# Gated graph layer: finishing each row block inside the edge loop, up to three blocks behind

### Which function is being tuned?

```python
def _L1_gnn_ref(x, src, dst, ...):
    Wh = x @ W_w + W_b
    Uh = x @ U_w + U_b
    Vh = x @ V_w + V_b
    sigma = jax.nn.sigmoid((Wh * attn_l)[src] + (Wh * attn_r)[dst])
    sum_sigma_h = jax.ops.segment_sum(Vh[src] * sigma, dst, num_segments=N)
    sum_sigma = jax.ops.segment_sum(sigma, dst, num_segments=N)
    h = Uh + sum_sigma_h / (sum_sigma + 1e-06)
    mu = jnp.mean(h, axis=-1, keepdims=True)
    var = jnp.mean((h - mu) ** 2, axis=-1, keepdims=True)
    h = jax.nn.relu((h - mu) / jnp.sqrt(var + 1e-06) * gamma + beta)
    return h

def _L1_ffn_ref(x, W1, b1, Wg, bg, Wd, bd):
    H = jax.nn.gelu(x @ W1 + b1, approximate=False)      # 256 -> 1024
    probs = jax.nn.softmax(H @ Wg + bg, axis=-1)         # 8 experts
    assign = jnp.argmax(probs, axis=-1)
    # out[row] = probs[row, e] * (H[row] @ Wd[e] + bd[e]) for e = assign[row]

x = x + _L1_gnn_ref(_layernorm(x), src, dst, ...)
x = x + _L1_ffn_ref(_layernorm(x), ...)
```

### What was edited?

Each engine now walks through the 225 groups and 27 further steps; behind the work of a step stand the pieces of a finished block's tail that fall due, for up to three blocks at different distances: division, residual, both norms, transposes, W1 product, Gelu, gate logits. The bias of the first product enters as three bf16 rows through TensorE. The normalized rows go to DRAM and come back in one load of the routing stage. To make room in SBUF and PSUM the gather ring has 8 slots in place of 10, and the PSUM banks of the turned one-hots and of the sums are single. The old stage stays for edge lists of the other kind and is passed by here; the expert weights are now loaded in the routing stage.

```diff
-RING = 10
+RING = 8
...
-        total = [sb(f"total{k}", [P, 2 * D]) for k in range(2)]
-        p_oT = [ps(f"p_oT{k}", [ST, 1024], BF16) for k in range(2)]; p_b = ps("p_b", [P, H, D]); p_s = ps("p_s", [P, H, D])
-        p_sg = [ps(f"p_sg{k}", [P, 2 * D]) for k in range(2)]
+        total = sb("total", [P, 2 * D]); h = total[:, 0:D]; den = total[:, D:2 * D]; U = [sb(f"U{k}", [P, D]) for k in range(2)]
+        gam = sb("gam", [P, D]); bet = sb("bet", [P, D]); w1 = sb("w1", [P, KC, F]); wgt = sb("wg", [P, FC, NE]); bg = sb("bg", [P, NE])
+        b1S = sb("b1S", [ST, F], BF16); onesS = sb("onesS", [ST, P], BF16)
...
+        xn = [sb(f"xn{k}", [P, D]) for k in range(2)]; xT = sb("xT", [P, KC * P]); HT = sb("HT", [P, F])
+        b1 = HT[0:1, :]; b1m = total[0:1, :].bitcast(BF16)
+        p_tt = ps("p_tt", [P, 512]); p_oT = p_tt[0:ST, 0:H * P // 2].bitcast(BF16); p_tl = p_tt[:, 256:512]; p_b = ps("p_b", [P, H, D]); p_s = ps("p_s", [P, H, D])
+        p_sg = ps("p_sg", [P, 2 * D]); p_h = ps("p_h", [P, F])
...
+        def each_step(group, tail):
+
+            for g in range(NG4 + 3 * QC):
+                if g < NG4:
+                    group(g)
+                b, i = divmod(g, QC)
+                for back in (3, 2, 1):
+                    if 0 <= b - back < NB:
+                        tail(b - back, i + (back - 1) * QC)
 
         with nc.Block() as block:
             @block.sync
             def _(sp):
                 with when_even(C, sp, 1):
+                    sp.dma_start(b1, A["fb1"].rearrange("(a f) -> a f", a=1)).then_inc(s_b1, 16)
+                    sp.dma_start(gam[:, :], A["gamma"].partition_broadcast(P)).then_inc(s_w, 16)
+                    sp.dma_start(bet[:, :], A["beta"].partition_broadcast(P)).then_inc(s_w, 16)
+                    sp.dma_start(w1[:, :, :], A["fW1"].rearrange("(c p) f -> p c f", p=P)).then_inc(s_w, 16)
+                    sp.dma_start(wgt[:, :, :], A["fWg"].rearrange("(c p) e -> p c e", p=P)).then_inc(s_w, 16)
+                    sp.dma_start(bg[:, :], A["fbg"].partition_broadcast(P)).then_inc(s_w, 16)
+
+                    def load_u(b):
+                        sp.dma_start(U[b % 2][:, :], C.u_d[b * P:(b + 1) * P, :]).then_inc(s_u[b % 2], 16)
+
+                    load_u(0)
+                    load_u(1)
                     for b in range(NB):
-                        sp.wait_ge(s_tot, 2 * b + 2)
-                        sp.dma_start(C.agg_d[b * P:(b + 1) * P, :], total[b % 2][:, :]).then_inc(s_totd[b % 2], 16)
+                        if b + 2 < NB:
+                            sp.wait_ge(s_ur, b + 1)
+                            load_u(b + 2)
+                        sp.wait_ge(s_xn, b + 1)
+                        sp.dma_start(C.xf_d[b * P:(b + 1) * P, :], xn[b % 2][:, :]).then_inc(s_xfd[b % 2], 16)
                     for k in range(2):
-                        sp.wait_ge(s_totd[k], 16 * ((NB + 1 - k) // 2))
+                        sp.wait_ge(s_xfd[k], 16 * ((NB + 1 - k) // 2))
...
+                    def tail(b, i):
+                        x = C.X[:, b * D:(b + 1) * D]
+                        if i == 1:
+                            v.wait_ge(s_tot, 2 * b + 2)
+                            nc.vector.reciprocal(den, den).then_inc(s_d, 1)
+                            v.wait_ge(s_d, 4 * b + 1)
+                            nc.vector.tensor_tensor(h, h, den, ALU.mult).then_inc(s_d, 1)
+                            v.wait_ge(s_u[b % 2], 16 * (b // 2 + 1))
+                            v.wait_ge(s_d, 4 * b + 2)
+                            nc.vector.tensor_tensor(h, h, U[b % 2][:, :], ALU.add).then_inc(s_ur, 1)
+                            v.wait_ge(s_ur, b + 1)
+                            nc.vector.bn_stats(st[:, :], h).then_inc(s_d, 1)
+                            v.wait_ge(s_d, 4 * b + 3)
+                            nc.vector.bn_aggr(mv[:, :], st[:, :]).then_inc(s_d, 1)
+                            v.wait_ge(s_d, 4 * b + 4)
+                            nc.vector.tensor_scalar(rstd[:, :], mv[:, 1:2], 1e-6, None, ALU.add).then_inc(s_var, 1)
+                        if i == 3:
+                            if b == 0:
+                                v.wait_ge(s_w, 80)
+                            v.wait_ge(s_std, b + 1)
+                            nc.vector.reciprocal(rstd[:, :], rstd[:, :]).then_inc(s_q, 1)
+                            nc.vector.scalar_tensor_tensor(out=h, in0=h, scalar=mv[:, 0:1], in1=gam[:, :], op0=ALU.subtract, op1=ALU.mult).then_inc(s_q, 1)
+                            v.wait_ge(s_q, 6 * b + 2)
+                            nc.vector.scalar_tensor_tensor(out=h, in0=h, scalar=rstd[:, 0:1], in1=bet[:, :], op0=ALU.mult, op1=ALU.add).then_inc(s_q, 1)
+                            v.wait_ge(s_q, 6 * b + 3)
+                            nc.vector.scalar_tensor_tensor(out=x, in0=h, scalar=0.0, in1=x, op0=ALU.max, op1=ALU.add).then_inc(s_q, 1)
+                            v.wait_ge(s_q, 6 * b + 4)
+                            nc.vector.bn_stats(st2[:, :], x).then_inc(s_q, 1)
+                            v.wait_ge(s_q, 6 * b + 5)
+                            if b >= 1:
+                                v.wait_ge(s_xn, b)
+                            nc.vector.bn_aggr(mv2[:, :], st2[:, :]).then_inc(s_q, 1)
+                            v.wait_ge(s_q, 6 * b + 6)
+                            nc.vector.tensor_scalar(rstd2[:, :], mv2[:, 1:2], 1e-5, None, ALU.add).then_inc(s_var2, 1)
+                        if i == QC + 3:
+                            v.wait_ge(s_std2, b + 1)
+                            nc.vector.reciprocal(rstd2[:, :], rstd2[:, :]).then_inc(s_n, 1)
+                            v.wait_ge(s_n, b + 1)
+                            if b >= 2:
+                                v.wait_ge(s_xfd[b % 2], 16 * (b // 2))
+                                v.wait_ge(s_t2, b - 1)
+                            nc.vector.tensor_scalar(xn[b % 2][:, :], x, mv2[:, 0:1], rstd2[:, 0:1], ALU.subtract, ALU.mult).then_inc(s_xn, 1)
+                        if i == 2 * QC + 5:
+                            v.wait_ge(s_l, b + 1)
+                            nc.vector.tensor_tensor(C.lg[:, b, :], p_h[:, 0:NE], bg[:, :], ALU.add).then_inc(s_lg, 1)
+
+                    one_hot(0)
+                    one_hot(1)
+                    nc.vector.memset(onesS[:, :], 1.0).then_inc(s_bs, 1)
+                    nc.vector.memset(b1S[:, :], 0.0).then_inc(s_bs, 1)
+                    v.wait_ge(s_b1, 16)
+                    v.wait_ge(s_bs, 2)
+                    nc.vector.tensor_copy(b1S[0:1, :], b1).then_inc(s_bs, 1)
+                    v.wait_ge(s_bs, 3)
+                    nc.vector.tensor_tensor(b1, b1, b1S[0:1, :], ALU.subtract).then_inc(s_bs, 1)
+                    v.wait_ge(s_bs, 4)
+                    nc.vector.tensor_copy(b1m, b1).then_inc(s_bs, 1)
+                    nc.vector.tensor_copy(b1S[QP:QP + 1, :], b1).then_inc(s_bs, 1)
+                    v.wait_ge(s_bs, 6)
+                    nc.vector.tensor_tensor(b1, b1, b1m, ALU.subtract).then_inc(s_bs, 1)
+                    v.wait_ge(s_bs, 7)
+                    nc.vector.tensor_copy(b1S[2 * QP:2 * QP + 1, :], b1).then_inc(s_bs, 1)
+                    each_step(group, tail)
...
-                    def finish(b):
-                        act.wait_ge(s_sg, (b + 1) * QC)
-                        if b >= 2:
-                            act.wait_ge(s_totd[b % 2], 16 * (b // 2))
-                        nc.scalar.copy(total[b % 2][:, 0:D], p_sg[b % 2][:, 0:D]).then_inc(s_tot, 1)
-                        nc.scalar.activation(total[b % 2][:, D:2 * D], p_sg[b % 2][:, D:2 * D], ACT.Copy, bias=1e-6).then_inc(s_tot, 1)
-
-                    columns(0)
-                    columns(1)
-                    for g in range(NG4):
+                    def group(g):
                         act.wait_ge(s_t, g + 1)
                         if g >= 1:
                             act.wait_ge(s_use, g)
@@ -1965,19 +2051,48 @@
                         nc.scalar.activation(sv[g % 2][:, :, D:2 * D], tv[:, :, :], ACT.Sigmoid).then_inc(s_s, 1)
                         if g + 2 < NG4:
                             columns(g + 2)
-                        if g % QC == 1 and g > QC:
-                            finish(g // QC - 1)
-                    finish(NB - 1)
+
+                    def tail(b, i):
+                        if i == 0:
+                            act.wait_ge(s_sg, (b + 1) * QC)
+                            if b >= 1:
+                                act.wait_ge(s_q, 6 * b)
+                            nc.scalar.copy(total[:, 0:D], p_sg[:, 0:D]).then_inc(s_tot, 1)
+                            nc.scalar.activation(total[:, D:2 * D], p_sg[:, D:2 * D], ACT.Copy, bias=1e-6).then_inc(s_tot, 1)
+                        if i == 2:
+                            act.wait_ge(s_var, b + 1)
+                            nc.scalar.activation(rstd[:, :], rstd[:, :], ACT.Sqrt).then_inc(s_std, 1)
+                        if i == QC + 2:
```

(110 more changed lines are left out.)

242 lines of the change are left out of this document (149 added, 93 removed).

### What does the profiler show before the change?

One profiled execution on the slowest core, in us unless ns is written; L12 is line 12 of the kernel. 1 busy time (PEld: TensorE's weight loads), 2 busy tenths in 40 slices (PEclk: granted clock), 3 DMA queues, 4 the chain that ended last, 5 costly groups with the idle time before them and its releaser, 6 DMA issues. The chain is left out here.

```text
span 4562.3 us, 54803 instructions
## 1 busy us (share of the span) xinstructions
PE 2903.1 (64%) x18773; PEld 1516.4 (33%) x18774; DVE 2587.5 (57%) x5106; ACT 1427.3 (31%) x3206; POOL 1089.3 (24%) x1226
## 2 busy tenths in 40 slices
PE   0796666899978999338956243444444444458695
PEld 0574111333453334225633111111111111158685
DVE  3445888899958999616267244444444444576001
ACT  0344999100010000011200243444344344535231
POOL 0000000000000000020154655555555555400202
PEclk9998888899968999659977566666666666778898
DMA  2300000000010000022324655555555555440102
GB/s 68 94 13 16 1 1 1 29 10 20 4 33 33 10 20 3 3 82 85 95 88 130 175 166 166 154 165 166 162 158 166 163 157 163 130 155 24 54 32 72
DMA packets 220640, 372.03 MB, mean 82 GB/s; under 512 B 80893, under 2 KB 141323, under 8 KB 218722
## 3 DMA queue, kind: packets, MB, share of 16 engines
q0 software_dynamic: 81728, 261.09, 19.5%
q1 hardware_dynamic: 124168, 96.13, 6.8%
q10 hardware_dynamic: 14492, 11.60, 0.8%
HBM read 313.86 MB, written 55.40 MB: 81 GB/s over the span
## 5 line engine op out<-in xcount | busy, mean ns | idle before, releaser
L1907 POOL DMA_INDIRECT strips_G<-tab_d,ixq x882 | 845.4, 959 | 622.0 <-DVE strips_sv L1935 360.6
L999 PE MATMUL dense_p_o<-dense_W,feat 128*32 128x512 f32 (+1 forms) x8400 | 880.4, 543 | 27.6 <-DVE dense_W L941 27.4
L941 DVE SCALAR_TENSOR_TENSOR dense_W<-dense_B,steep,cnt 128x512 f32<-128x512 f32 (+1 forms) x1400 | 848.9, 678 | 60.7 <-PE dense_p_o L999 48.7
L1929 DVE TENSOR_TENSOR strips_tv<-strips_G,strips_p_b 128x1024 f32<-128x1024 f32 x225 | 274.1, 1218 | 701.5 <-remote 686.2
L1980 PE MATMUL strips_p_oT<-identb,strips_ohb 128*96 128x128 bf16 x900 | 127.3, 284 | 761.1 <-DVE strips_ohb L1918 630.3
L999 PEld LDWEIGHTS dense_p_o<-dense_W,feat 128*32 128x32 f32 x8400 | 361.8, 109 | 517.1 <-DVE dense_W L941 230.8
L1980 PEld LDWEIGHTS strips_p_oT<-identb,strips_ohb 128*96 128x96 bf16 x900 | 85.2, 162 | 1055.7 <-DVE strips_ohb L1918 851.8
L2000 PE MATMUL strips_p_sg<-strips_sv,strips_oh 128*32 128x512 f32 x1800 | 342.4, 845 | 125.0 <-issue 64.5
L1935 DVE TENSOR_TENSOR strips_sv<-strips_G,strips_p_s 128x1024 f32<-128x1024 f32 x225 | 274.9, 1222 | 141.8 <-ACT strips_p_s L1962 86.7
L1962 ACT ACTIVATE strips_p_s<-strips_tv 128x1024 f32<-128x1024 f32 x225 | 231.3, 1028 | 360.4 <-DVE strips_tv L1929 184.0
L1371 POOL MEMSET route_up<- 128x128 f32 x1 | 0.2, 205 | 1433.4 <-POOLq L137 1433.4
(11 more groups left out here) (395 smaller groups left out, 3968.1 us busy)
## 6 DMA issues: line engine op xcount, KB each, us to landing
experts_ew<-in_ew SPq DMA_DIRECT2D x16, 1024.0 KB
strips_G<-tab_d,ixq POOLq DMA_INDIRECT x882
dense_B<-rise_d SPq DMA_DIRECT2D x12, 1024.0 KB
dense_Wd<-in_fWd ACTq DMA_DIRECT2D x1, 8192.0 KB
tab_d<-feat SPq DMA_DIRECT2D x50, 128.0 KB, 2.5
tab_d<-gated_in_rowg SPq DMA_DIRECT2D x25, 256.0 KB, 2.0
agg_d<-strips_total SPq DMA_DIRECT2D x25, 256.0 KB
gate_S<-agg_d SPq DMA_DIRECT2D x25, 256.0 KB
```

What stands on the lines that cost most here:

```text
L941: o = nc.vector.scalar_tensor_tensor(out=out, in0=rise, scalar=C.steep[:, q * H + h:q * H + h + 1], in1=count, op0=ALU.max, op1=ALU.mult)
L999: m = nc.tensor.matmul(p_o[c % 2][h * MT:(h + 1) * MT, a, 0:n], feat[:, q, h, lo:lo + MT], W[t % 2][:, h, 0:n], start=(q == 0), stop=(q == ...
L1907: gp.indirect_dma_start(out=G[g % RING][:, j, :], out_offset=None, in_=C.tab3[:, :], in_offset=bass.IndirectOffsetOnAxis(ap=C.ixq[:, b * H ...
L1929: nc.vector.tensor_tensor(tv[:, :, :], G[g % RING][:, :, 0:D], p_b[:, :, :], ALU.add).then_inc(s_t, 1)
```

### How long did it take before?

| what | us |
|---|---|
| time, median of 3 runs | 4556.05 |
| the profiled execution: its own time; its span | 4563.78; 4562.3 |
| DVE, first and last instruction of the edge loop | 2508.82 to 3999.52 |
| one group's gathers: POOL busy on one, and in all (x882) | 0.959; 845.4 |
| POOL idle before the gathers; of it for the DVE product | 622.0; 360.6 |
| DVE idle before its sum L1929, nearly all "remote" | 701.5 |
| from adding the gate's bias (4201.83) to the slots (4216.04) | 14.2 |
| matmuls of the tiles (L2205, L2549), from 4260 on | 121.8 and 115.9 |

### What did the forecast say?

No engine computes all the time in the loop; POOL waits 6.94 us for a ring slot that DVE is slow to free, stalls read as instruction loading. 4556 - 139 (behind the loop) + 45 (stalls) = 4462 us, range 4410 to 4530.

### Faster or slower?

New time over old: 1.0028, so close to no change.

The changed kernel takes 4570.19 us in the median (14 runs) beside 4556.38 us for the kernel before (15 runs): a ratio of 1.0028, 95% interval 1.0018 to 1.0039. It is slower, by about 14 us. The profiled execution spans 4572.1 us, beside 4562.3.

A forecast was written before the change was run, and what follows sets the result against it.

The forecast's parts named there:

- the time behind the loop: From the loop's last product to the slots: about 79 us in place of 218, 139 us less.
- The drain: Behind the loop: the last three blocks' chain of norms, product, Gelu and gate takes some 40 us, an estimate.
- the routing with the wait for rows: Behind the loop: routing waits for the rows and shares the DMA with 8 MB of weights, about 25 us.
- the change of stages: Behind the loop: stage changes take about 12 us.
- the ring: Gather ring in the loop: eight slots do as well as ten, since a cycle issues only four groups.
- The strongest way to a slower kernel: Loop: gathers need the deep ring, a quarter longer over 1,490 us, ending near 4790 us; slower in all 0.10.
- fit into the idle time: Loop: added work per nine-group block, about 6 us DVE, 10 us ACT, 8 us TensorE, fits into idle time.
- more frequent stalls: Loop: 3.5 groups between stalls instead of 4, 0.2 us more a group, 45 us over 225 groups.
- the instruction loading that the prediction named: Loop: DVE's 10.01 us and ACT's 9.48 us stalls read as instruction loading held up behind the gathers.
- More TensorE work as such: Loop, rival from the experiments: additional TensorE work brings more or longer stalls, wherever it stands; no chance given.
- TensorE's granted clock: Loop, rival from the experiments without its own run: TensorE's mean clock, 0.64 before, 0.61 after; no chance given.

### Why was the prediction wrong?

**The main cause.** The change is slower because pieces of a finished block's tail (its norms, product, Gelu and gate) stand, in each engine's fixed order, in front of the product by which DVE finishes a group; most of what they delay that product by, GpSimd (POOL) pays, since all slots of its gather ring are taken and only that product frees one. The loop grew from 1489.8 to 1652.8 us, 163 us. DVE's idle time before that product grew from 141.8 to 357.8 us, and GpSimd's waits for it from 360.6 to 519.8 us, while what follows the loop shrank by 156.4 us. Without any tail in it that idle time was 141.8 us again, 216 less than with it, the loop was 181 us shorter (1444.9 us between its outer gathers, 1609.8 with the tail), and the kernel took 4361.43 us. Two pieces made most of it: three activation table loads a block on ScalarE (ACT), and one gate product in front of two transposes on TensorE.

**What was right: the time behind the loop.** The prediction put 79 us in the place of 218 and called that 139 us less (its three terms, 40, 12 and 25, add up to 77, a slip of 2 us); measured are 61.2 us in the place of 217.6, 156.4 less. The drain was put at some 40 us and took 29; the routing with the wait for rows was put at 25 and took 19.3, from its first instruction at 4207.6 to the first scatter at 4226.9, of which 4.9 lie behind the slots; the change of stages took 12.4, forecast as 12. The 8 MB of expert weights, now loaded beside the rows, cost no more than those 4.9 us.

**What was right: the ring.** That eight slots do as well as ten was argued from the silence of the DMA engines: when they fall silent, all that was issued has landed. The kernel before with eight slots took 0.9992 of its time with ten (0.9982 to 1.0001). The strongest way to a slower kernel that the prediction named, a loop whose rate goes with its slots, ending near 4790 us, didn't come about.

**The step that failed.** The prediction read that DVE, ACT and TensorE are idle for much of a cycle, said that 6, 10 and 8 us of work for each block "fit into the idle time", and so priced them at nothing. The amounts weren't the fault: the loop got 147 us more of DVE work, 128 of ACT and 306 of TensorE, some 6, 5 and 12 us a block. There is idle time too, but in one lump: while TensorE's results fail to come, DVE and ACT stand for some 10 us with nothing to give. After that all slots are full, POOL has stopped, and the engines run groups at 3.45 us each, with POOL waiting for the first. The pieces that cost most come after it, where the program's order has them. The three table loads show it in numbers: 96 us of loads, and 95 us gained (ratio 0.982 instead of 1.0028) when ACT stayed in one table. Moving the gate product one step earlier, with no work taken away, gained 86 us (ratio 0.9839), for it stood 3.58 us in front of the transposes that ACT waited for.

That the idle time can hold the work when the order is right shows in the kernel with both edits (one table for ACT and the gate product a step earlier), whose DVE work in the loop is 148 us more than before the change. Its idle time before the sums fell by 186 us (701.5 to 515.7), that before the products grew by only 38 (141.8 to 179.8), and the loop took 1501.6 us, 12 more than before the change. In the changed kernel the idle time before the sums gave up even more, 211 us (701.5 to 490.2), but 216 us of new idle time stood before the products. What counted was not the share of idle time but the order in which the waits ended.

**The term that was mis-sized, for a wrong reason.** The loop was to lose 45 us to more frequent stalls, because more instructions were to be loaded behind the gathers; that took 0.2 us a group, where the 6.94 us that POOL waits in a cycle, spread over 3.5 groups instead of 4, give 0.25 and 56 us. It lost 163, and not by more frequent stalls: ACT stood over 4 us before its copy of the transposes 54 times (514 us) before the change and 47 times (466 us) after it, though TensorE ran 37% more matmuls in the loop (4,914 for 3,596 in the records). The loads of instructions don't match the stalls either. From 2509 to 4000 us, before the change, the DMA view has these, for 54 stalls:

```profile
q8 instruction: 31, 0.51, 0.1%
q14 instruction: 28, 0.23, 0.0%
```

Their times don't match either: from 3022 to 3044 us the same view shows no such packet, and a stall ended there at 3038.77. So the instruction loading that the prediction named isn't what holds the engines, at least not load by load. What the stalls now do is fall into step with the tail: two in each block of nine groups, on the same two groups nearly every time, where they used to drift, one in every four groups or so.

**The rival that fell.** More TensorE work as such isn't the cause: with ACT in one table all of it stayed and 95 us were gained, with the gate product one step earlier all of it stayed and 86 us were gained. TensorE's granted clock, 0.64 between the outer gathers before and 0.61 after, isn't the main cause either: with the tail's products left out it was 0.59, and the outer gathers lay 119.5 us closer together than in the changed kernel. It may have a part in the gains. What stays open is why the two gains together brought 143 us and not 181. Each alone had shortened the loop by 98 and 94 us between its outer gathers, 192 together, and the whole tail had cost it 165, so the sum was not to be had; what the stalls and the clock took of it wasn't tried.

### What carries over to other kernels?

Work put into the idle time of a loop is free only if it stands where the wait stands; how much idle time there is doesn't tell. Find the instruction that frees the buffer the producer waits for (here the DVE product), and count every microsecond that the new pieces put in front of it on any engine, table loads included, as if it were on the critical path; here most of it was. Look twice at functions that need another activation table: 75 loads cost 95 us. And don't let one block's product stand in front of another block's transposes that a third engine waits for: one number in the order of steps was worth 86 us here, and made the change a gain (4483.65 us beside 4559.46 for the kernel before in the same session).

### What did the runs show of the hardware?

TensorE's completions can reach another engine much later than its records end. In the kernel before, the timeline has these matmuls:

```profile
3027.78 0.42 PE L1980 MATMUL strips_p_oT<-identb,strips_ohb 128*96 128x128 bf16 x4 [3.16 <-issue]
...
3028.04 0.60 PE L1989 MATMUL strips_p_b<-wrs,strips_ohT 96*128 96x256 bf16 x4
```

The copy on ACT that waits for the transposes of 3027.78, and by the program for nothing but TensorE, started at 3038.77, 10.99 us after their recorded start and with 9.48 us of idle time before it; at groups without a stall that copy followed 0.9 to 1.6 us after the start in 164 of 171 cases. A stall of over 4 us came before this copy 54 times in the loop. This one fell while GpSimd issued gathers one behind another, and ended when they had drained: the last was issued at 3035.50, and the DMA engines fell silent around 3039. The longest, while the ring first filled, was 29.6 us of idle time. The profile charges the time to "remote" or to a stage long past. The Trainium skill, page "Perfetto Trace Analysis", section "Tensor Engine Instruction (MATMUL, LD_WEIGHTS)", says that the end of a TensorE record is estimated from the instruction's size and isn't observed. The trace fits that, as the copy started 10.57 us after the end that the records give (3028.20); no run here shows the real end, so whether the matmuls or the news of them came late isn't known. What delays them there was not found; it isn't the number of slots, as with eight the loop had 53 such stalls and 1438.9 us between the outer gathers.

A change of activation table took 1283 ns in each of the 75 cases, and alternating sigmoid, Gelu and square root costs three of them a round. The Trainium skill, page "ScalarE activation tables: per-element evaluation and per-set limits", section "What a function is on this engine", gives the same 1283 ns. Plain copies on ACT between sigmoids needed none: the loop of the kernel before, with 225 groups of sigmoids and copies, has a single load. The next instruction began 10 to 20 ns after the end of a load (4082.27 and 1.28 us, then 4083.57), so the rows show nothing paid beside it.
